# A fused graph and mixture-of-experts block: the first group's own term as four matrix products, and a new order of the opening

**Profiler page.** How to read it: one execution, slowest core, us unless ns; L and a number is a source line. 1 busy time by engine, 2 the same in 40 slices (tenths; PEclk the granted TensorE clock), 3 DMA queues, 4 the chain that set the end, 5 groups by cost and what they waited for, 6 DMA issues and landing times. The chain is left out here.

```text
span 330.4 us, 6801 instructions
## 1 busy us (share of the span) xinstructions
PE 320.2 (97%) x1719; PEld 264.5 (80%) x1719; DVE 289.2 (88%) x963; ACT 242.2 (73%) x471; POOL 179.1 (54%) x273
## 2 busy tenths in 40 slices
PE   5999999999999999999999999999999999999995
PEld 2668787888888888888888888888888888878685
DVE  2668889999989999998989999898999989979982
ACT  1465788877787878778786888778688777868640
POOL 4639093755829284573919476392837649062200
PEclk9799999999999999999999999999999999999999
DMA  5921519183463817455371836537191744217092
GB/s 160 283 64 46 240 34 327 56 277 112 157 205 88 290 48 240 147 194 175 124 253 37 282 102 194 195 109 248 52 320 52 249 141 165 94 37 262 6 303 54
DMA packets 39946, 53.04 MB, mean 161 GB/s; under 512 B 2506, under 2 KB 31732, under 8 KB 39924
## 3 DMA queue, kind: packets, MB, share of 16 engines
q1 hardware_dynamic: 39696, 52.77, 49.2%
q10 hardware_dynamic: 228, 0.02, 0.1%
HBM read 47.54 MB, written 4.46 MB: 157 GB/s over the span
## 5 line engine op out<-in xcount | busy, mean ns | idle before, releaser
L653 ACT ACTIVATE g_sb<-bankH,mb1T 128x512 f32<-128x512 f32 x128 | 86.4, 687 | 27.4 <-PE bankH L1187 27.0
L987 DVE TENSOR_TENSOR gc<-g_sb,c_bc 128x512 f32<-128x512 f32 x128 | 86.7, 699 | 2.1 <-issue 1.8
L995 DVE TENSOR_TENSOR gc_lo<-gc,gc_hi 128x512 fp32r<-128x512 f32 x120 | 81.5, 698 | 1.9 <-ACT gc_hi L663 1.9
L663 ACT ACTIVATE gc_hi<-gc 128x512 fp32r<-128x512 f32 x120 | 72.9, 631 | 3.1 <-DVE gc L987 1.6
L1187 PE MATMUL bankH<-zT_hi,w_lo 128*128 128x512 f32 x128 | 54.8, 428 | 0.2
L492 POOL TENSOR_TENSOR gap<-top 128x4 f32<-128x4 f32 x14 | 2.9, 210 | 91.3 <-DVE top L930 91.3
L1187 PE MATMUL bankH<-zT_lo,w_hi 128*128 128x512 f32 x128 | 50.5, 395 | 0.0
L1187 PE MATMUL bankH<-zT_hi,w_hi 128*128 128x512 f32 x128 | 50.5, 394 | 0.0
L1187 PE MATMUL bankY<-gc_hi,w_lo 128*128 128x512 f32 x120 | 49.3, 411 | 0.0
L1187 PE MATMUL bankY<-gc_lo,w_hi 128*128 128x512 f32 x120 | 47.4, 395 | 0.0
L1187 PE MATMUL bankY<-gc_hi,w_hi 128*128 128x512 f32 x120 | 47.2, 393 | 0.0
(11 more groups left out here) (147 smaller groups left out, 643.9 us busy)
## 6 DMA issues: line engine op xcount, KB each, us to landing
c_bc<-c_row SPq DMA_DIRECT2D x64, 512.0 KB, 5.7
adj_sb<-in_adj SPq DMA_DIRECT2D x16, 512.0 KB, 7.6
x_sb<-in_x SPq DMA_DIRECT2D x16, 256.0 KB, 6.6
out<-o_sb SPq DMA_DIRECT2D x16, 256.0 KB, 2.3
w_sb<-in_L_ffn_w SPq DMA_DIRECT2D x2, 512.0 KB, 5.8
c_lines<-cT SPq DMA_DIRECT2D x16, 48.0 KB
W_sb<-in_L_gnn_W SPq DMA_DIRECT2D x2, 128.0 KB, 5.5
c_row<-c_whole SPq DMA_DIRECT2D x16, 16.0 KB, 1.4
```

The lines of the kernel that those rows point to most:

```text
L653: nc.scalar.activation(g_sb[:, e, :], bankH[e % 2][:], ACT.Gelu, bias=mb1T[:, e:e + 1]).then_inc(g_ready, 1)
L663: nc.scalar.activation(gc_hi[:, e % DEPTH, :], gc[:, e % DEPTH, :], ACT.Copy).then_inc(hi_ready, 1)
L987: nc.vector.tensor_tensor(gc[:, e % DEPTH, :], g_sb[:, e, :], c_bc[:, i.parity, e, :], ALU.mult).then_inc(gc_ready, 1)
L995: nc.vector.tensor_tensor(gc_lo[:, e % DEPTH, :], gc[:, e % DEPTH, :], gc_hi[:, e % DEPTH, :].bitcast(F32), ALU.subtract).then_inc(lo_read ...
```

**Timings so far.**

| | before |
|---|---|
| device time, median of 3 runs | 332.04 us (331.15 to 332.3) |
| the profiled execution: time, span | 332.29 us, 330.4 us |
| TensorE (PE) busy | 320.2 us, 97% |
| VectorE (DVE) busy | 289.2 us, 88% |
| ScalarE (ACT) busy | 242.2 us, 73% |
| GpSimd (POOL) busy | 179.1 us, 54% |
| TensorE busy from 0 to 4, 4 to 8, 8 to 12 us | 2.47, 1.82, 4.00 us |
| granted TensorE clock from 8 to 9, 9 to 10, 10 to 12, 12 to 13, 13 to 14 us | 1.00, 0.59, 0.50, 0.70, 1.00 |
| longest single wait of TensorE from 0 to 50 us | 2.2 us, until the small weights landed |
| longest single wait of TensorE from 30 us on | 0.8 us |
| first x, first adjacency: first engine that waited for it went on at | 5.33 us, 6.90 us |

**Computes.**

```python
def _layernorm(x, axis=-1, eps=1e-05):
    m = jnp.mean(x, axis=axis, keepdims=True)
    v = jnp.var(x, axis=axis, keepdims=True)
    return (x - m) / jnp.sqrt(v + eps)

def _L0_gnn_ref(x, adj, eps, W1, b1, W2, b2):      # W1 128x256, W2 256x128
    aggregated = jnp.einsum('bnm,bmd->bnd', adj, x)
    h = (1.0 + eps) * x + aggregated               # (1 + eps) * x is a node's own term
    h = jax.nn.relu(h @ W1 + b1)
    return h @ W2 + b2

def _moe(tokens, router_w, w1, b1, w2, b2):        # 8 experts, 128x128 each, top 2
    logits = tokens.astype(jnp.float32) @ router_w.astype(jnp.float32).T
    probs = jax.nn.softmax(logits, axis=-1)
    rw, re = jax.lax.top_k(probs, TOP_K)
    rw = rw / jnp.maximum(rw.sum(-1, keepdims=True), 1e-12)
    combine = jnp.zeros((N, E), tokens.dtype).at[jnp.arange(N)[:, None], re].set(rw)
    out = tokens
    for e in range(E):
        h = jax.nn.gelu(tokens @ w1[e] + b1[e], approximate=False)
        y = h @ w2[e] + b2[e]
        out = out + combine[:, e:e + 1] * y
    return out

x = x + _L0_gnn_ref(_layernorm(x), adj, ...)
x = x + _L0_ffn_ref(_layernorm(x), ...)            # _moe over all 8192 tokens
```

**Change tried.**

- The loads. W1, b2 and the second x are issued only after the first x has landed, so that the first x and the first adjacency share the queue with the small loads of ScalarE alone.
- The own term of group 0. It is no longer added to the adjacency by VectorE. The adjacency is transposed as it lands, and `aggregate` does four products of 128 columns of xn with the diagonal matrix into the same bank.
- The layer norm of group 0. GpSimd computes only the reciprocal root (two operations instead of four, and before the diagonal matrix); VectorE subtracts the mean directly.
- Small weights later. TensorE transposes the adjacency of group 0 ahead of the small weights. Of the products of `keep_busy`, the third, a full one, becomes half as wide and moves ahead of the adjacency, and the one between `ffn1` and `ffn2` of group 0 is gone.
- Orders. In the opening (groups 0 to 3, before the loop) all engines get a new order. ScalarE makes `w1_hi` after the second group's layer norm, VectorE makes `w1_lo` after `z_scale` of group 0. The loop and the end are as before.

```diff
--- before.py
+++ after.py
@@ -361,6 +361,7 @@
 
             sp.dma_start(x_sb[:, 0], rows(group[0], x_rows)).then_inc(x_in[0], 16)
             sp.dma_start(adj_sb[:, 0], rows(group[0], adj_rows)).then_inc(adj_in[0], 16)
+            sp.wait_ge(x_in[0], 16)
             sp.dma_start(W1_sb[:], W1).then_inc(W1_landed, 16)
             sp.dma_start(b2_bc[:], b2.partition_broadcast(P)).then_inc(b2_landed, 16)
             sp.dma_start(x_sb[:, 1], rows(group[1], x_rows)).then_inc(x_in[1], 16)
@@ -374,9 +375,9 @@
             write_row(group[0])
             read_rows(group[0], 0)
             read_rows(group[0], 1)
+            write_lines(group[0])
             read_rows(group[0], 2)
             read_rows(group[0], 3)
-            write_lines(group[0])
             write_row(group[1])
             read_rows(group[1], 0)
 
@@ -446,6 +447,10 @@
 
                 after(pool, xn_ready, n.count(1, 0))
                 nc.gpsimd.tensor_tensor(ve1[:], mv1[:, :, 1], ln_eps[:], ALU.add).then_inc(ln1_small, 1)
+                if n.k is None and n.c == 0:
+                    pool.wait_ge(ln1_small, 1)
+                    nc.gpsimd.tensor_tensor(rs1[:], ve1[:], half[:], ALU.pow).then_inc(ln1_small, 3)
+                    return
                 nc.gpsimd.tensor_tensor(nm1[:], mv1[:, :, 0], minus[:], ALU.mult).then_inc(ln1_small, 1)
                 pool.wait_ge(ln1_small, n.count(4, 2))
                 nc.gpsimd.tensor_tensor(rs1[:], ve1[:], half[:], ALU.pow).then_inc(ln1_small, 1)
@@ -525,28 +530,27 @@
             const(nc.gpsimd.memset(one[:], 1.0))
             const(nc.gpsimd.memset(mb2_sb[:], 0.0))
             assert const.n == CLEARED
+            ln1_rstd(group[0])
             pool.wait_ge(eps_landed, 16)
             const(nc.gpsimd.tensor_scalar(eps1[:], eps1[:], 1.0, None, ALU.add))
             const(nc.gpsimd.tensor_scalar(diag[:], ident[:], eps1[:, 0:1], None, ALU.mult))
             assert const.n == DIAG
-            ln1_rstd(group[0])
-            pool.wait_ge(self_added, NC)
-            add_self(nc.gpsimd, pool, group[1])
             pool.wait_ge(b2_landed, 16)
             add_bias(group[0])
+            add_self(nc.gpsimd, pool, group[1])
             ln1_rstd(group[1])
             const(nc.gpsimd.memset(lg[:], LOWEST))
             const(nc.gpsimd.memset(c_lines[:].bitcast(F32), 0.0))
             const(nc.gpsimd.memset(zeros[:].bitcast(F32), 0.0))
             assert const.n == CONSTS
+            add_self(nc.gpsimd, pool, group[2])
             add_bias(group[1])
             ln2_rstd(group[0])
+            ln1_rstd(group[2])
             residual(group[0])
-            add_self(nc.gpsimd, pool, group[2])
             add_self(nc.gpsimd, pool, group[3])
+            ln2_rstd(group[1])
             add_bias(group[2])
-            ln2_rstd(group[1])
-            ln1_rstd(group[2])
             gap_first(group[1])
             combine_weights(group[1])
 
@@ -686,54 +690,54 @@
             aT_copy(group[0])
             adjT_copy(group[1], 0)
             adjT_copy(group[1], 1)
-            act.wait_ge(w1_landed, 16)
-            nc.scalar.activation(w1_hi[:], w1_sb[:], ACT.Copy).then_inc(w_high, 1)
             act.wait_ge(setup_dve, SETUPS)
             hidden_relu(group[0], 0)
             hidden_relu(group[0], 1)
             normalise(group[1])
+            act.wait_ge(w1_landed, 16)
+            nc.scalar.activation(w1_hi[:], w1_sb[:], ACT.Copy).then_inc(w_high, 1)
             aT_copy(group[1])
             act.wait_ge(w2_landed, 16)
             nc.scalar.activation(w2_hi[:], w2_sb[:], ACT.Copy).then_inc(w_high, 1)
             hidden_relu(group[1], 0)
             hidden_relu(group[1], 1)
             z_high(group[0])
+            normalise(group[2])
             gelu(group[0], 0)
+            adjT_copy(group[2], 0)
...
@@ -840,8 +844,8 @@
 
                 dve.wait_ge(ln1_small, n.count(4, 4))
                 for t in range(T):
-                    last = nc.vector.tensor_scalar(xn[:, n.parity, t, :], x_sb[:, n.parity, t, :], nm1[:, t:t + 1],
-                                                   rs1[:, t:t + 1], ALU.add, ALU.mult)
+                    last = nc.vector.tensor_scalar(xn[:, n.parity, t, :], x_sb[:, n.parity, t, :], mv1[:, t, 0:1],
+                                                   rs1[:, t:t + 1], ALU.subtract, ALU.mult)
                 last.then_inc(xn_ready, 1)
 
             def a_low(n):
@@ -1025,75 +1029,73 @@
 
             setup.n = 0
             ln1_stat(group[0])
-            dve.wait_ge(pool_const, DIAG)
-            add_self(nc.vector, dve, group[0])
             normalise(group[0])
+            ln1_stat(group[1])
             dve.wait_ge(small_T_ps, 1)
             setup(nc.vector.tensor_copy(rwT[:], bankO[:, 0:E]))
             setup(nc.vector.tensor_copy(mb1T[:], bankO[:, E:2 * E]))
             setup(nc.vector.tensor_copy(b1_sb[:], bankO[:, 2 * E:2 * E + HC]))
             split(rwT_parts[:, 0:E], rwT_parts[:, E:2 * E], rwT[:])
-            ln1_stat(group[1])
             dve.wait_ge(W1_landed, 16)
             split(W1_hi[:], W1_lo[:], W1_sb[:])
             a_low(group[0])
-            dve.wait_ge(w_high, 1)
-            nc.vector.tensor_tensor(w1_lo[:], w1_sb[:], w1_hi[:].bitcast(F32), ALU.subtract).then_inc(w1_split, 1)
+            ln1_stat(group[2])
             first_residual(group[0])
             ln2_stat(group[0])
             a_low(group[1])
+            dve.wait_ge(b2_rows, 16 * (PARTS - 1))
+            nc.vector.tensor_copy(mb2[:], mb2_sb[:]).then_inc(mb2_split, 1)
+            low_rows = slice(AGAIN * E, (AGAIN + 1) * E)
+            dve.wait_ge(mb2_split, 1)
+            nc.vector.tensor_tensor(mb2[low_rows], mb2_sb[low_rows], mb2[low_rows].bitcast(F32),
+                                    ALU.subtract).then_inc(mb2_split, 1)
             z_centre(group[0])
             z_scale(group[0])
-            ln1_stat(group[2])
+            dve.wait_ge(w_high, 1)
+            nc.vector.tensor_tensor(w1_lo[:], w1_sb[:], w1_hi[:].bitcast(F32), ALU.subtract).then_inc(w1_split, 1)
             z_low(group[0])
...
 
@@ -1194,7 +1196,10 @@
             def adj_transposes(n, g):
                 if absent(n):
                     return
-                pe.wait_ge(self_added, n.count(NC, NC))
+                if n.k is None and n.c == 0:
+                    pe.wait_ge(adj_in[n.parity], n.loads())
+                else:
+                    pe.wait_ge(self_added, n.count(NC, 0))
                 if n.k is None and n.c > 0:
                     pe.wait_ge(adjT_ready, n.count(GG, g + 1 - GG))
                 for c in range(NC):
@@ -1208,10 +1213,17 @@
                     return
                 pe.wait_ge(xn_ready, n.count(1, 1))
                 pe.wait_ge(adjT_ready, n.count(GG, GG))
+                own = n.k is None and n.c == 0
+                if own:
+                    pe.wait_ge(pool_const, DIAG)
                 for g in range(GG):
                     for c in range(NC):
                         last = mm(banks_of(n).agg[:, g * N:(g + 1) * N], xn[:, n.parity, g * NC + c, :],
-                                  adjT[:, g, c, :], c == 0, c == NC - 1)
+                                  adjT[:, g, c, :], c == 0, c == NC - 1 and not own)
+                    for c in range(NC if own else 0):
+                        at = g * N + c * P
+                        last = mm(banks_of(n).agg[:, at:at + P], xn[:, n.parity, g * NC + c, :], diag[:], False,
+                                  c == NC - 1)
                 last.then_inc(agg_ps, 1)
 
             def ffn1(n, j):
@@ -1348,20 +1360,20 @@
                     last = nc.tensor.transpose(bankO[:, t * P:(t + 1) * P], yT[:, t * P:(t + 1) * P], ident[:])
                 last.then_inc(o_ps, 1)
 
-            def keep_busy(bank):
-
-                mm(bank[:], ident[:], ident[:].unsqueeze(1).to_broadcast([P, T, P]), True, True)
+            def keep_busy(bank, tiles=T):
+
+                mm(bank[:, 0:tiles * P], ident[:], ident[:].unsqueeze(1).to_broadcast([P, tiles, P]), True, True)
 
             pe.wait_ge(pool_const, 2)
             keep_busy(bankH[1])
             keep_busy(bankH[1])
+            keep_busy(bankH[1], T // 2)
+            adj_transposes(group[0], 0)
+            adj_transposes(group[0], 1)
             pe.wait_ge(small_weights, 16 * 3)
             nc.tensor.transpose(bankO[:, 0:E], rw_sb[:], ident[0:E, 0:E])
             nc.tensor.transpose(bankO[:, E:2 * E], mb1_sb[:], ident[0:E, 0:E])
             nc.tensor.transpose(bankO[:, 2 * E:2 * E + HC], b1_rows[:], ident[0:HC, 0:HC]).then_inc(small_T_ps, 1)
-            keep_busy(bankH[1])
-            adj_transposes(group[0], 0)
-            adj_transposes(group[0], 1)
             keep_busy(bankH[1])
             aggregate(group[0])
             adj_transposes(group[1], 0)
@@ -1369,52 +1381,51 @@
             pe.wait_ge(setup_dve, SETUPS)
             ffn1(group[0], 0)
             ffn1(group[0], 1)
-            keep_busy(bankH[1])
```

(127 more changed lines are left out.)

**After the run.** New time over old: 1.0068, so slower.

The changed kernel is slower: 334.42 us, median of 20 runs (331.32 to 336.56), against 331.80 us for the kernel before, also 20 runs (330.43 to 333.53). The ratio is 1.0068, with a 95% interval of 1.0046 to 1.0090. Ratios here are formed from the single executions in the fast state (19 of the 20 here) and not from the two medians, and differ from the quotient of the medians by up to 0.2%.

The account below looks back on a forecast made before the run. The prediction took TensorE to bound the kernel. It summed 1.5 us from the opening and 0.4 us of adjacency transposes already done to about 1.9 us, forecasting 330.1 us, range 328.6 to 331.7.

Parts of the forecast that it names:

- TensorE bounds this kernel: Whole kernel: TensorE is the limit from the second slice to the last but one, so opening savings reach the end one for one.
- may close a few tenths of gaps: Order behind the opening: the reordered mix may close a few tenths of a us of gaps further.
- The aggregation of group 0: Opening, TensorE: starts near 9.6 and ends near 12.0 us, four own products (about 0.5 us) included, 2 us earlier.
- The first dense layer comes 1.5 us earlier: Opening: split of W1 ready at 13.2 us, VectorE losing 0.76 us of additions; layer near 13.3 instead of 14.82 us.
- The second dense layer comes 2 us earlier: Opening: 2 us gained as the 1.02 us filler goes and the ReLU no longer stands behind w1_hi.
- The first expert product comes at 26.2 us: End of the opening: 26.2 instead of 27.74 us, with 0.4 us of adjacency transposes already done.
- the forecast of 1.9 us: Total gain: 1.5 us up to the first expert product plus 0.4 us of adjacency transposes, about 1.9 us.
- The strongest way to the other side: First dense layers at half clock, VectorE late for experts: takes back 3 us, giving 333.2 us; chance of slower 0.08.

**Why the prediction was wrong.**

**The main cause.** The new order puts TensorE's transposes of z of group 1 (the second layer norm's result) two expert products and a block of adjacency transposes earlier than before, when z is not ready. TensorE sits idle 1.71 us from 30.56 us on, and the granted clock then falls to 0.50 (1.2 GHz) among the expert products, for 3.5 us in one profile and 7 us in another. With the idle time filled by two products that nobody reads, the changed kernel took 331.20 us in place of 334.58 us on the same chip (the kernel before: 331.81 us), and its clock stayed at 1.00 (2.4 GHz); with the transposes put back behind two more expert products it took 331.08 us, against 332.12 us for the kernel before on that chip. The clock, not the wait as such, is most of the cost of this wait. From the first expert product of group 0 to that of group 2 the changed kernel took 33.73 us in one profile, with 1.7 us of full-speed time withheld by the clock, and 35.41 us in another, with 3.4 us withheld. It took 32.13 us with filler in the wait and 31.83 us with useful work there. That is 1.6 and 3.3 us for the clock and 0.3 us for the idle time. The single executions agree: of 20, the one with a mean clock of 1.00 took 331.32 us, the seven at 0.994 or 0.995 took 333.65 us on average, and the twelve at 0.983 to 0.990 took 334.96 us.

The Trainium skill's page "TensorE: Matmul & The Clock Gate" (What's actually happening) has the clock at two levels, 1.2 and 2.4 GHz, set by how busy the engine has been. The traces here agree: values between 0.50 and 1.00 occur only in stretches that hold a change of level. In the changed kernel the granted clock was 1.00 up to 34.8 us, 0.91 from 34.8 to 35.1 us and 0.50 from 35.1 to 38.4 us.

**Point by point.**

- "TensorE bounds this kernel", so what the opening saves "should reach the end one for one". This is the step that failed. It took the order behind the opening for neutral ("may close a few tenths of gaps") and never set it against the time at which its inputs are ready. The trace before had the answer (VectorE's last operation on z of group 1, and TensorE's transposes of it):

```profile
32.73 0.69 DVE L901 TENSOR_TENSOR z<-z,rs 128x512 f32<-128x512 f32 x1
```

```profile
33.48 0.66 PE L1248 MATMUL bankA<-ident,z 128*128 128x128 f32 x4
```

  VectorE finished z at 32.73 + 0.69 = 33.42 us, and TensorE began 0.06 us behind it: there was no slack. After the change TensorE reached this step at 30.56 us, 2.9 us earlier (0.94 us by the opening, the rest because two expert products, the transpose of the combine weights and a block of adjacency transposes no longer stand between the first expert product and it), while z came only 33.42 - 32.20 = 1.2 us earlier. The difference is the wait of 1.7 us. And filling this idle time with useful work saved only 0.3 us over filling it with unread products, so in this stretch TensorE's time did not pass to the end one for one either.
- The aggregation of group 0 starts near 9.6 and ends near 12.0 us, "with the four own products (about 0.5 us) in it". It ran from 9.30 to 12.09 us: the end was right, but by two errors that cancel. It started 0.3 us earlier, and the four own products took about 0.9 us (those of the first graph 0.44 us, from 10.17 to 10.61 us).
- The first dense layer comes 1.5 us earlier, near 13.3 us. It came 0.88 us earlier, at 13.94 us. The term was sized without the loads: W1, b2 and the second x are issued after the first x has landed, so VectorE waited 1.14 us for the second x, the split of W1 ended at 13.85 us as before, and the second adjacency landed late enough for TensorE to sit idle 1.00 us before its transposes.
- The second dense layer comes 2 us earlier, because the filler of 1.02 us ahead of it goes. It came 1.2 us earlier (16.70 against 17.90 us): the filler had covered a wait, and TensorE now sat idle 0.87 us there for the ReLU.
- The first expert product comes at 26.2 us, with 0.4 us of adjacency transposes already done, 1.9 us in all. It came at 26.80 us, 0.94 us earlier and not 1.5, with those transposes done. So about 0.94 + 0.4 = 1.3 us were there to be had. With the wait cured by useful work the kernel was 1.0 us below the kernel before (ratio 0.9956, 0.9922 to 0.9991); with filler in the wait the ratio was 0.9983 (0.9964 to 1.0002), and with the old order behind the new opening 1.0009 (0.9988 to 1.0029), neither of which shows a gain. Even without the wait the forecast of 1.9 us would have been too large.
- The strongest way to the other side is a half clock in the first dense layers with VectorE late for the experts, 333.2 us. The two ingredients were the right ones, in the wrong place. The clock stayed at 1.00 through the first dense layers, fewer fillers or not, and fell behind a wait that the order made. That the time of 334.42 us lies near this rival's 333.2 us is in part luck.

**What else was in the time.** The new opening alone, with the old order behind it, took 332.22 us, ratio 1.0009 (0.9988 to 1.0029), so it is not what costs. A GpSimd product of the combine weights that took 2.75 us in the first profile, in place of 0.24 us, made TensorE wait 1.73 us there. The lag behind the kernel before grew by 1.9 us across it (from 0.54 to 2.42 us), so in that execution it cost as much as the clock. It is not needed for the loss: a second profile of the same kernel had the product at 0.23 us and a longer half clock, and took 334.62 us. How many executions it hits is not known.

**What made z late.** VectorE's centring of z took 1.51 us beside a GpSimd addition of 1.28 us on the same kind of data, started 0.3 us earlier. With the addition moved away it took 0.68 us, TensorE's wait fell to 0.90 us, no half clock followed in that profile, and the kernel took 332.01 us (the kernel before: 332.12 us). The Trainium skill's page "SBUF — State Buffer" (SBUF: two separate sides) says that VectorE, when it reads two operands from SBUF, and GpSimd share a pair of ports, and that whoever starts first holds it for the whole instruction. The trace agrees: the addition ended at 29.58 + 1.28 = 30.86 us, and the centring, started at 29.90, ended 0.55 us after that. The GpSimd product of 2.75 us does not fit this by its recorded start: it begins 0.16 us ahead of the first of four VectorE operations with two operands (62.08 us) and ends at 64.67 us, 0.11 us behind the last of them.

**What stays open.** Why executions at a mean granted clock of 1.00 still differ by 2 us and more (the kernel before, on one chip: 330.81 to 335.20 us) was not settled; the GpSimd product that sometimes takes 2.75 us is a candidate, as it cost 1.9 us in one profile, but it was seen in only two. Nor was it traced what limits the stretch between the first expert products of groups 0 and 2, where 1.7 us of idle TensorE cost 0.3 us.

**What to carry to other kernels.**

Before an operation is moved ahead on the bounding engine, find in the trace when its input is ready and how long the engine had waited for it: a start right behind the producer's end means that there is no slack. A wait on TensorE costs more than its length where the clock falls behind it, and then among the dense work; look at the granted clock in the microseconds after each long idle time (1.7 us here), and put useful work there, or filler if there is none. A median that contradicts a timeline up to some point is best tried with exactly that point filled.

**What the hardware showed that was not expected.**

- An idle time of 1.7 us on TensorE was followed, 2.8 us after its end in one profile and 2.3 us in the other, by 3.5 and 7 us at half clock; one of 0.9 us in the same place was not, in the one profile of it, though two of its ten executions had a mean clock of 0.989 and 0.995. Of the 20 runs of the changed kernel 19 had a mean clock of 0.983 to 0.995, and the one at 1.00 took 331.32 us. With the wait filled, or with useful work in it, all 20 runs had 0.998 or more.
- It does not follow every time. The kernel before idled 2.17 us at 5.3 us and was granted 0.50 from 10 to 12 us; the kernel with the old opening and the new middle idled 2.1 us at the same place and kept 1.00 there. The kernel with filler in the later wait idled 1.43 us up to 13.40 us and kept 1.00 as well.
- Half clock in the opening, among fillers, cost nothing that is seen. Of 19 executions of the kernel before on one chip, twelve had a mean clock of 0.993 to 0.995 and took 331.86 us on average, and seven at 1.00 took 332.16 us. The profile of that kernel has 0.994, and its one half clock is in the opening.
- GpSimd's product of 128x32 elements took 0.24 us, or 2.75 us in two of the eight profiles, beside VectorE's products with two operands back to back. Its start relative to VectorE's operations differed by less than 0.1 us between the kernel before, where it took 0.25 us, and the changed kernel.
